# Pairwise bilinear products: part of W moved to GpSimd's queue, two pairs of x moved to SyncE's

**Profiler page.** One profiled execution on the slowest core, in us unless ns is written; L12 is line 12 of the kernel. 1 busy time (PEld: TensorE's weight loads), 2 busy tenths in 40 slices (PEclk: granted clock), 3 DMA queues, 4 the chain that ended last, 5 costly groups with the idle time before them and its releaser, 6 DMA issues.

```text
span 671.9 us, 7778 instructions
## 1 busy us (share of the span) xinstructions
PE 580.1 (86%) x3144; PEld 320.0 (48%) x3144; DVE 596.8 (89%) x976; ACT 98.2 (15%) x97; POOL 10.9 (2%) x22
## 2 busy tenths in 40 slices
PE   5989997999969999799987989979998899999950
PEld 3544554545426454354544445444454545445430
DVE  2979997999969999799997999979998899999970
ACT  2111110111102111110111102011110111111000
POOL 0000010000000001000000001000010000000000
PEclk9999998899999999999998999989997899999995
DMA  9999999999999999999999999999999999999996
GB/s 367 423 435 428 423 430 426 439 429 428 434 428 432 435 437 413 424 436 434 431 413 438 434 431 427 416 435 430 429 421 425 430 425 429 437 435 434 429 435 291
DMA packets 12831, 285.14 MB, mean 424 GB/s; under 512 B 1680, under 2 KB 1680, under 8 KB 2192
## 3 DMA queue, kind: packets, MB, share of 16 engines
q1 hardware_dynamic: 10800, 272.37, 94.9%
q0 software_dynamic: 2016, 12.59, 4.5%
HBM read 24.91 MB, written 260.05 MB: 424 GB/s over the span
## 4 chain that ended last, share of the span: by engine, by line
DMA 52%; DVE 42%; PE 2%; issue 1%; ACT 0%; DVEq 0%
DMA y<-ring 51%; DVE ring L311 42%; PE psum L217 1%; PE psum L202 1%; DMA x_sb<-x 1%; ACT x_t L294 0%; ACT x_t L293 0%; ACT x_t L292 0%; DVEq L266 0%; DVEq L115 0%
## 5 line engine op out<-in xcount | busy, mean ns | idle before, releaser
L311 DVE TENSOR_TENSOR ring<-psum,x_sb 128x1024 f32<-128x1024 f32 (+15 forms) x976 | 596.8, 693 | 55.2 <-DMA y<-ring 41.2
L217 PE MATMUL psum<-w_sb,x_t 64*128 64x512 f32 (+7 forms) x2880 | 541.9, 497 | 55.4 <-DVE ring L311 39.9
L217 PEld LDWEIGHTS psum<-w_sb,x_t 64*128 64x128 f32 x2880 | 289.2, 190 | 288.2 <-DVE ring L311 221.6
L292 ACT COPY x_t<-psum 128x1024 f32<-128x1024 f32 x32 | 32.4, 1014 | 520.1 <-PE psum L202 520.1
L202 PE MATMUL psum<-ident,x_sb 128*128 128x128 f32 x264 | 39.0, 295 | 12.6 <-DVE ring L311 5.4
L202 PEld LDWEIGHTS psum<-ident,x_sb 128*128 128x128 f32 x264 | 30.8, 150 | 39.8 <-issue 29.1
L293 ACT COPY x_t<-psum 64x1024 f32<-64x1024 f32 x32 | 32.3, 1010 | 0.4
L294 ACT COPY x_t<-psum 64x1024 f32<-64x1024 f32 x32 | 32.2, 1005 | 0.4
L333 POOL DMA_DIRECT2D x_sb<-x x10 | 6.7, 675 | 485.4 <-DVE ring L311 485.4
L323 POOL DMA_DIRECT2D words<-x x6 | 3.5, 588 | 0.3 <-issue 0.3
L292 ACT ACT_TABLE_LOAD x1 | 1.3, 1283 | 0.9 <-PEq L354 0.9
## 6 DMA issues: line engine op xcount, KB each, us to landing
y<-ring SPq DMA_DIRECT2D x62, 4096.0 KB, 20.4
x_sb<-x POOLq DMA_DIRECT2D x4, 1920.0 KB, 29.7
w_sb<-w SPq DMA_DIRECT2D x4, 1024.0 KB, 11.6
x_sb<-x POOLq DMA_DIRECT2D x2, 2048.0 KB, 29.6
x_sb<-x SPq DMA_DIRECT2D x3, 1024.0 KB, 25.0
w_sb<-w SPq DMA_DIRECT2D x2, 1280.0 KB, 18.5
w_sb<-w SPq DMA_DIRECT2D x1, 768.0 KB, 6.7
x_sb<-x SPq DMA_DIRECT2D x1, 544.0 KB, 3.6
```

The source lines that it names most:

```text
L217: product = nc.tensor.matmul(in_psum(slot, lo, hi), x_t[rows, entry(LEFT[lo], h), :], w_sb[rows, col:col + (hi - lo) * D], start=True, sto ...
L292: nc.scalar.copy(x_t[:, same, :], turned)
L311: last = nc.vector.tensor_tensor(in_ring(place + lo % FILL, hi - lo), in_psum(n % SLOTS, lo, hi), right_factors(tile, lo, hi), ALU.mult)
```

**Timings so far.**

| | before |
|---|---|
| time, median of 3 | 673.67 us (673.24 to 673.84) |
| profiled execution, its own time | 673.71 us |
| its span in the trace | 671.9 us |
| PE / VectorE / ScalarE busy | 580.1 / 596.8 / 98.2 us |
| moved | 285.14 MB, mean 424 GB/s |
| VectorE idle, ended by a store of the ring | 41.2 us |
| PE weight loads idle, ended by VectorE | 221.6 us |

**Task.**

```python
# inputs (2048, 32, 64) fp32, W (496, 64, 64) fp32
idx_i, idx_j = np.triu_indices(F, k=1)
vi = inputs[:, idx_i, :]
vj = inputs[:, idx_j, :]
vidots = jnp.einsum('bpd,pde->bpe', vi, W)
return vidots * vj          # (2048, 496, 64) fp32, 260 MB
```

**Patch.** The last 14 of the 31 units of W are no longer loaded by SyncE's queue but by GpSimd's, at the start, in four transfers: two parts, each of rows 0 to 119 and rows 120 to 127, with a small transfer of `words` after the second transfer of the first part and after the first transfer of the second. Of the six later pairs of x, only pairs 4 and 6 stay in GpSimd's queue, divided as before; pairs 2, 3, 5 and 7 are loaded whole by SyncE's queue, each right behind the store that holds the last unit of the buffers it takes. Pairs 3 and 5 were whole before, in GpSimd's queue. The waits follow.

```diff
-PARTED = (2, 4, 6, 7)
+PARTED = (4, 6)
 RETURN = 16 + SHIFT - (SKIPPED + ROWS - X_CUT)
-CUTS = (SHIFT,) + (RETURN,) * len(PARTED) + (16 - SHIFT,)
+CUTS = (SHIFT,) + (RETURN,) * (len(PARTED) + 2) + (16 - SHIFT,)
-W_GROUPS = (0, 2, 5, 9, 13, 17, 21, 26, FILLS)
+W_GROUPS = (0, 2, 5, 9, 13, 17)
+LATE_HALF = (FILLS - W_GROUPS[-1]) // 2
...
+CUT_ROWS = ((0, X_CUT), (X_CUT, ROWS))
+def last_store_of(tile):
+    return ((tile + 1) * FILLS - 1) // CHUNK_FILLS
...
+        def late_w(of, lo, hi, part):
+            return of[lo:hi, W_GROUPS[-1] * PIECE:].rearrange("p (h q e) -> p h q e", h=2, q=2)[:, :, part, :]
...
             for n in range(STORES):
                 store(n)
+                for pair in range(X_BUFS // X_BATCH, TILES // X_BATCH):
+                    if pair not in PARTED and n == last_store_of(X_BATCH * pair - X_BUFS + X_BATCH - 1):
+                        buf = X_BATCH * pair % X_BUFS
+                        sp.dma_start(x_sb[:, buf:buf + X_BATCH, 0:F * D],
+                                     x_rows_of[:, X_BATCH * pair:X_BATCH * (pair + 1), :]).then_inc(whole_loaded, 16)
...
-                            if buf == 0 and which in W_GROUPS:
+                            if buf == 0 and which == W_GROUPS[-1]:
+                                pe.wait_ge(w_late_loaded, 16 * 2 * len(CUT_ROWS))
+                            elif buf == 0 and which in W_GROUPS:
                                 pe.wait_ge(w_loaded[W_GROUPS.index(which)], 16)
...
             load_words(CUTS[shifts], shifts)
-            for tile in range(X_BUFS, TILES, X_BATCH):
+            for part in range(2):
+                for cut, (lo, hi) in enumerate(CUT_ROWS):
+                    nc.gpsimd.dma_start(late_w(w_sb, lo, hi, part), late_w(w, lo, hi, part)).then_inc(w_late_loaded, 16)
+                    if cut != part:
+                        shifts += 1
+                        load_words(CUTS[shifts], shifts)
+            for pair in PARTED:
...
-                for lo, hi in x_rows(tile // X_BATCH):
+                for lo, hi in CUT_ROWS:
...
-                if tile // X_BATCH in PARTED:
-                    shifts += 1
-                    load_words(CUTS[shifts], shifts)
+                shifts += 1
+                load_words(CUTS[shifts], shifts)
```

More of the change, by code:

```diff
@@ L76 @@
 assert all(PLACE["turn", t, X_PARTS[0]] == t * TILE_FILLS for t in range(TILES + 1))
-def x_rows(pair):
-    cuts = (0, X_CUT, ROWS) if pair in PARTED else (0, ROWS)
-    return list(zip(cuts, cuts[1:]))
+CUT_ROWS = ((0, X_CUT), (X_CUT, ROWS))
+def last_store_of(tile):
+    return ((tile + 1) * FILLS - 1) // CHUNK_FILLS
 assert X_BUFS == 2 * X_BATCH and TILES % X_BATCH == 0
-assert FILLS * FILL == PAIRS and CHUNK * STORES == TILES * PAIRS and CHUNK_FILLS * FILL == CHUNK
+assert FILLS * FILL == PAIRS and W_GROUPS[-1] + 2 * LATE_HALF == FILLS and CHUNK * STORES == TILES * PAIRS and CHUNK_FILLS * FILL == CHUNK
 def first_pair(i):
@@ L141, in bilinear_kernel @@
         pair_loaded = [sem(f"pair_loaded{b}") for b in range(X_BUFS // X_BATCH)]
+        whole_loaded = sem("whole_loaded")
         words_loaded = [sem(f"words_loaded{n}") for n in range(len(CUTS))]
@@ L144, in bilinear_kernel @@
         w_loaded = [sem(f"w_loaded{g}") for g in range(len(W_GROUPS) - 1)]
+        w_late_loaded = sem("w_late_loaded")
         ident_zero = sem("ident_zero")
@@ L281, in _ @@
                             pair = tile // X_BATCH
-                            dmas = sum(len(x_rows(p)) for p in range(2 + pair % 2, pair + 1, 2))
-                            act.wait_ge(pair_loaded[pair % 2], 16 * dmas)
+                            if pair in PARTED:
+                                before = [p for p in PARTED if p <= pair and p % 2 == pair % 2]
+                                act.wait_ge(pair_loaded[pair % 2], 16 * len(CUT_ROWS) * len(before))
+                            else:
+                                before = [p for p in range(X_BUFS // X_BATCH, pair + 1) if p not in PARTED]
+                                act.wait_ge(whole_loaded, 16 * len(before))
                         act.sem_inc(x_ready, 1)
@@ L326, in _ @@
             load_words(CUTS[shifts], shifts)
-            for tile in range(X_BUFS, TILES, X_BATCH):
-                by_vector = PLACE["products", tile - X_BUFS + X_BATCH - 1, FILLS - 1]
+            for part in range(2):
[5 more added lines that the diff above has]
+            for pair in PARTED:
+                by_vector = PLACE["products", X_BATCH * pair - X_BUFS + X_BATCH - 1, FILLS - 1]
                 pool.wait_ge(freed[by_vector % SLOTS], by_vector // SLOTS + 1)
-                buf = tile % X_BUFS
-                for lo, hi in x_rows(tile // X_BATCH):
+                buf = X_BATCH * pair % X_BUFS
+                for lo, hi in CUT_ROWS:
                     nc.gpsimd.dma_start(x_sb[lo:hi, buf:buf + X_BATCH, 0:F * D],
-                                        x_rows_of[lo:hi, tile:tile + X_BATCH, :]).then_inc(
+                                        x_rows_of[lo:hi, X_BATCH * pair:X_BATCH * (pair + 1), :]).then_inc(
                                             pair_loaded[buf // X_BATCH], 16)
-                if tile // X_BATCH in PARTED:
-                    shifts += 1
-                    load_words(CUTS[shifts], shifts)
+                shifts += 1
+                load_words(CUTS[shifts], shifts)
             load_words(CUTS[shifts + 1], shifts + 1)
```

**Outcome.** The edit cost 2.2% of the run time.

The changed kernel takes 689.23 us (687.03 to 689.73, 4 runs) against 673.67 us: slower, ratio 1.0223 (95% interval 1.021 to 1.0236). That is 15.6 us more, outside the forecast range. The profiled execution took 687.03 us with a span of 685.2 us, 13.3 us longer than the span before. It is the fastest of the four; the other three took 1.9 to 2.7 us more, and none of them has a trace.

What follows compares the result with a forecast made beforehand. The prediction took the transfers to bound the kernel from end to end. Start and store queue cost nothing and the engine split nearly cancels (-0.7 to +1.1 us), giving 673.4 us, range 671.0 to 675.6.

Steps and rivals of the forecast that it cites:

- the mean engine keeps its load: Whole kernel: all 285 MB stay, no bytes are moved out, so the average engine has the same work.
- engine time per byte taken as equal in either queue: GpSimd's and SyncE's queues: about the same time per byte, from 4.5% of the time for 4.4% of the bytes.
- Two queues that load at once: At the start: late W competes with early W and first x; first store 3 us later, costing nothing.
- The late first store: Near the start: store 0 goes out 3 us later at no cost, having stood queued about 12 us behind loads.
- The rival that was named: Start and end: engine 4 last by itself, early W starves first stores; 1.1 + 2 us, about 676.5 us; slower 0.20.
- The four whole pairs of x in the store queue: Store queue: single stores delayed 4.9 us, but two stores always queued, so no engine runs dry; no cost.
- The split between the engines: At the end: engine 4 takes 1.1 us more, engines 5 to 11 lose 0.7 us; -0.7 to +1.1 us.

Runs made afterwards that it cites:

- `w_alone`: Against the changed kernel, the divided late W waits for the early W to land, and tiles 1 to 3 of x wait for it; 694.69 us (one run).

**Why the prediction was wrong.**

**The cause.** The forecast was 673.4 us, range 671.0 to 675.6; measured were 689.23 us. The late W, the last 14 of the 31 units, was not only moved to GpSimd's queue but divided into rows 0 to 119 and rows 120 to 127, and a load divided in this way filled SBUF at about half the rate (180 to 220 GB/s by itself, in `w_alone`). With the changed kernel the first 50 us moved 291 GB/s in place of 404; the 5.65 MB that were missing take 13.1 us at 430 GB/s, and the profiled span grew by 13.3 us. (The median grew by 15.6 us; the other three executions have no trace.) With the same W loaded in the same queue at the same time in transfers of all 128 rows the kernel took 677.86 us in place of 689.23 us, and from 4 to 28 us the transfers ran at 418 to 428 GB/s.

**The step that failed** was that the mean engine keeps its load because no bytes were added, with engine time per byte taken as equal in either queue. That price came from GpSimd's transfers of x in the kernel before (4.5% of the time for 4.4% of the bytes). Those have the same division, but they run beside stores, which read SBUF, and only a twentieth of the traffic is theirs. In the 30 to 32 us in which such a pair loads, the kernel before moved 422 to 428 GB/s with divided pairs and 424 to 429 GB/s with whole ones. Beside the stores the first divided pair got at most 0.43 MB through in 4 us, 108 GB/s, and so stayed under the roughly 200 GB/s that a divided load reaches alone. The late W moves in a stretch where all traffic writes SBUF. A price per byte was carried from a stage that moved 422 to 428 GB/s with divided pairs in it to one that moved 222 to 299 GB/s (8 to 40 us) with the divided W.

**What sets the half rate.** It is the division and not the queue. Alone in GpSimd's queue the divided W moved at 180 to 220 GB/s. In SyncE's queue the same division moved at 144 to 224 GB/s, and the kernel took 689.90 us, against 678.28 us with W undivided in that queue. Nor does it need an engine that gets no rows, as the cut at row 120 is meant to leave one: cut into rows 0 to 63 and 64 to 127, with a DMA share of 1.01 to 1.03, W moved at 217 to 222 GB/s, half of the 430 GB/s of whole loads.

Why a divided load is slow no run here shows. Which engine takes which row of the 120, or of the 64, was not seen in a trace, and whether the limit lies on the side of SBUF or on that of HBM, whose rows are divided by the same cut, was not tried apart. So the division as cause is shown; what in it costs the rate is not.

**Two queues that load at once** were rightly priced at nothing. With W undivided, GpSimd's queue (677.86 us) and SyncE's queue (678.28 us) give nearly the same time. In the first of them the first store went out 1.3 us later than in the kernel before, at 23.28 us, and landed at 43.5 us, before the 44.4 us of that kernel: a delay of this size was absorbed.

**The late first store.** It was forecast 3 us later, an estimate, and absorbed by 12 us of queue. It went out 4.6 us later, less than those 12 us. But the loads ahead of it took about 13 us longer themselves, and it landed at 57.4 in place of 44.4 us. The slack had been worked out against a queue of loads at full rate. The rival that was named, that the early W arrives late enough to starve the stores, pointed at the right stretch, but at 2 us, and by sharing of bandwidth and not by loss of it: TensorE waited 12.2 us for W.

**The four whole pairs of x in the store queue** were forecast to cost nothing. In its profiled execution the changed kernel lost about 0.2 us of its span outside the first 50 us, which agrees. It is not exact: with W undivided and four pairs of x divided again, and pairs 3 and 5 still whole in SyncE's queue, 1.0 us remained (674.73 us), of which no run tells the source.

**The split between the engines** was forecast to move the end by -0.7 to +1.1 us (the latter for engine 4), which held up as far as it shows: the ends of the two profiles match. No trace here was read by engine: that the rows go round the engines, and that engine 4 is the one spared, stayed a supposition. Left idle on the mean engine from 640 us on are 0.16 x 32 = 5.1 us before and 0.12 x 45 = 5.4 us after. That the division does have a value showed when it was taken away. With W undivided and only two pairs of x divided, one engine should have 230 KB more than in the kernel before, if the rows go round the engines as the cuts suppose; the kernel took 4.2 us longer, and in the last 8 us of its span the DMA share was 0.08 and 0.04, about one engine of 16. Dividing two more pairs of x, again in GpSimd's queue, gave back 3.1 us. That these pairs change their queue as well is hardly what cost the 4.2 us: the changed kernel has them in SyncE's queue too, and the end of its profile matches. So the division of W cost 13 us in the first 50 us, for a relief worth some 4 us. At 430 / 16 = 27 GB/s 230 KB are 8.5 us, so by this estimate about half of them was hidden behind the other engines.

**What to carry to other kernels.**

Price a transfer by rows from the stage in which it will run: the same division that cost nothing measurable beside stores (422 to 428 GB/s with divided pairs, 424 to 429 with whole ones) left 222 to 299 GB/s where all traffic loads SBUF, against 418 to 428 with undivided W. Unload the engine that ends last in stages where the queue that you divide is a small part of the traffic, and keep loads at the start in transfers of all 128 rows. And read GB/s beside the DMA share: here the share stayed at 1.00 to 1.06 from 8 to 40 us while the rate was 222 to 299 GB/s.

**What the runs showed of the hardware that was not expected.**

- A load of W divided into 120 and 8 rows moved at 180 to 220 GB/s in GpSimd's queue and 144 to 224 GB/s in SyncE's, and into 64 and 64 rows at 217 to 222 GB/s, against 418 to 430 GB/s for 128 rows. The packets of the engines count as busy all the while (DMA share 0.89 to 1.06 in the stretches shown).
- Mixed with whole loads from the other queue, such transfers pull both down: 222 to 299 GB/s in all between 8 and 40 us, in the slowest stretches hardly more than the divided ones reach alone.
- What looks like one engine's surplus is a last stretch with a DMA share near 1/16 (0.0625): 0.08 and 0.04 in the last 8 us where it had been 0.08 in the last 4.
